# Small factors of a graph network kernel moved into PSUM, and the last layer's own rows added in seven pieces

**Trace summary.** One profiled execution on the slowest core, in us unless ns is written; L12 is line 12 of the kernel. 1 busy time (PEld: TensorE's weight loads), 2 busy tenths in 40 slices (PEclk: granted clock), 3 DMA queues, 4 the chain that ended last, 5 costly groups with the idle time before them and its releaser, 6 DMA issues.

```text
span 2331.5 us, 11794 instructions
## 1 busy us (share of the span) xinstructions
PE 807.0 (35%) x2563; PEld 411.2 (18%) x2563; DVE 1359.9 (58%) x1883; ACT 350.6 (15%) x456; POOL 1414.5 (61%) x1261
## 2 busy tenths in 40 slices
PE   9619999501001610000017777750001880000000
PEld 2104555201001200000003333320000660000000
DVE  9918888683112159944979999999804541290000
ACT  0044665300000001200020000001100550010000
POOL 7836777788777785873047775000872077457776
PEclk9859999755555755555555555555555895555555
DMA  3193444510000021001022211001001100100010
GB/s 101 53 399 110 124 126 133 187 71 8 2 14 5 13 64 54 15 11 61 0 82 45 48 41 42 20 8 43 20 13 60 47 15 12 63 18 25 25 29 15
DMA packets 74628, 129.57 MB, mean 56 GB/s; under 512 B 32542, under 2 KB 57759, under 8 KB 72167
## 3 DMA queue, kind: packets, MB, share of 16 engines
q1 hardware_dynamic: 24214, 69.63, 7.9%
q0 software_dynamic: 40064, 18.67, 5.8%
q10 hardware_dynamic: 10320, 40.98, 4.9%
HBM read 61.47 MB, written 57.58 MB: 51 GB/s over the span
## 4 chain that ended last, share of the span: by engine, by line
POOL 45%; DVE 20%; issue 18%; DMA 8%; PE 6%; ACT 1%; DVEq 1%; SPq 0%; POOLq 0%; ACTq 0%; PEldq 0%
POOL bufG L655 9%; POOL ring_rows L620 9%; POOL out L632 7%; POOL xd L642 6%; POOL landing L660 6%; PE ps L739 4%; POOL cand_feeders L655 4%; DVE bufB L2058 3%; DMA xs<-in_x 2%; DVE bufN L2070 2%; POOL messages L660 1%; DVE bufB L1378 1%; PE ps L936 1%; DMA ring_rows<-xd 1%; POOL short_slots L660 1%
## 5 line engine op out<-in xcount | busy, mean ns | idle before, releaser
L655 POOL DMA_INDIRECT bufG<-edge_table,x_src_i x138 | 204.4, 1481 | 359.7 <-DMA edge_table<-xd 217.1
L903 PE MATMUL ps<-w2c_sb,bufN 65*128 65x384 f32 x392 | 266.2, 864 | 151.0 <-DVEq L2069 80.2
L642 POOL DMA_INDIRECT xd<-in_x,dst_i x196 | 263.1, 1342 | 62.0 <-issue 59.1
L620 POOL DMA_INDIRECT ring_rows<-edge_table,ring_idx x196 | 191.1, 975 | 175.9 <-DMA ring_idx<-src_slot_i 115.4
L632 POOL DMA_INDIRECT out<-ring_rows,ring_idx x196 | 202.2, 1032 | 105.4 <-issue 57.8
L620 POOL DMA_INDIRECT ring_rows<-node_records,ring_idx x196 | 198.0, 1010 | 100.3 <-issue 61.4
L903 PEld LDWEIGHTS ps<-w2c_sb,bufN 65*128 65x128 f32 x392 | 124.7, 331 | 291.5 <-issue 180.4
L1467 DVE TENSOR_TENSOR xs<-xs,bufG 128x1344 f32<-128x1344 f32 (+1 forms) x15 | 22.0, 1465 | 259.0 <-DMA bufG<-landing 257.7
L660 POOL DMA_INDIRECT landing<-bufG,x_own_i x138 | 133.9, 970 | 42.1 <-issue 42.1
L820 PE MATMUL ps<-bufB,link_f 128*128 128x32 f32 x10 | 3.2, 411 | 404.5 <-DVEq L1539 310.2
L2070 DVE TENSOR_REDUCE bufN<-bufB 128x64 f32<-128x1024 f32 x98 | 117.0, 1205 | 0.0
(11 more groups left out here) (451 smaller groups left out, 2190.7 us busy)
## 6 DMA issues: line engine op xcount, KB each, us to landing
bufB<-in_x ACTq DMA_DIRECT2D x27, 512.0 KB
out<-bufB ACTq DMA_DIRECT2D x25, 512.0 KB
edge_table<-xd SPq DMA_DIRECT2D x12, 672.0 KB, 3.0
bufG<-landing SPq DMA_DIRECT2D x12, 672.0 KB, 6.0
node_records<-bufA SPq DMA_DIRECT2D x4, 1700.0 KB, 9.8
node_records<-bufG SPq DMA_DIRECT2D x4, 1700.0 KB, 9.9
bufN<-in_wt_cols ACTq DMA_DIRECT2D x30, 224.0 KB, 3.5
bufG<-in_x SPq DMA_DIRECT2D x4, 1600.0 KB, 12.7
```

The lines of the kernel that those rows point to most:

```text
L620: pool.indirect_dma_start(ring_rows[:, h, c * width:(c + 1) * width], None, table, bass.IndirectOffsetOnAxis(ap=ring_idx[:, h, c:c + 1], a ...
L642: pool.indirect_dma_start(xd[:, c, :], None, x[0:NR, :], bass.IndirectOffsetOnAxis(ap=dst_i[:, c:c + 1], axis=0)).then_inc(xd_landed if c ...
L655: pool.indirect_dma_start(dest(c), None, table, bass.IndirectOffsetOnAxis(ap=idx[:, c:c + 1], axis=0)).then_inc(landed, 16)
L903: mm(ps[:, k % 6, 0:R_DIM], hid[s][:, c * P:(c + 1) * P], w2c_sb[:], start=True, stop=True).then_inc(r_ready, 1)
```

**Starting point.**

| what | us |
|---|---|
| time, median of 3 runs | 2332.02 |
| profiled execution, its time | 2333.28 |
| its span | 2331.5 |
| POOL busy | 1414.5 |
| VectorE (DVE) busy | 1359.9 |
| first gather to first scatter of the second layer (line 655 to 660) | 934.19 to 1018.04 |
| the same, fourth layer, first convolution | 1634.54 to 1710.43 |
| the same, fourth layer, second convolution | 1870.21 to 1956.93 |
| VectorE's wait for `bufG<-landing` ahead of line 1467, all three | 257.7 |
| first scatter to the output (line 632) | 2059.84 |

**Reference program.**

```
x = layernorm(x + L0(x, src, dst))           # 10 steps of APPNP
x = layernorm(x + L1(x, attn_w, src, dst))   # attention over the edges of a node
x = layernorm(x + L2(x, edge_weight, ...))   # an equivariant convolution
x = layernorm(x + L3(x, W1, b1, W2, b2))     # two GCN convolutions with self loops
layernorm(x) = (x - mean(x)) / sqrt(var(x) + 1e-5)      # over the 32 features
gcn: agg[dst] += dinv[src] * dinv[dst] * h[src];  out = agg + b
```

**Change tried.** Means, reciprocal deviations, the leaf mask, and copies of `dinv_d`, `dinv_s` and of one attention row lie in PSUM. The scaling by 1.1 is folded into the centring, and the copy of `xs` to `bufN` into its output. In the last layer the bias is added to `xd` first and the product with `dinv_d` squared is taken and added in seven pieces. The last sums write their product to PSUM.

```diff
+        ln_mean = ps[:, 6, 0:T]
+        ln_rstd = lambda c: ps[:, 4 + c % 2, 64 * c:64 * c + part(c).stop - part(c).start]
+        leaf, dinv_ps, attn_ps = ps[:, 5, 0:T], ps[:, 4, 0:T], ps[:, 4, 256:256 + D]
+        out_s, out_d = ps[:, 0, 0:T], ps[:, 0, 256:256 + T]
...
-                    link(V.tensor_reduce(lnv[:, cols], yc, AX.X, ALU.add))
-                    link(V.tensor_scalar(lnv[:, cols], lnv[:, cols], 1.0 / D, None, ALU.mult))
-                    V.tensor_tensor(yc, yc, lnv[:, cols].unsqueeze(2).to_broadcast([P, w, D]), ALU.subtract).then_inc(centered, 1)
+                    link(V.tensor_reduce(ln_mean[:, cols], oc, AX.X, ALU.add))
+                    link(V.tensor_scalar(ln_mean[:, cols], ln_mean[:, cols], (by or 1.0) / D, None, ALU.mult))
+                    mean_c = ln_mean[:, cols].unsqueeze(2).to_broadcast([P, w, D])
+                    if by is None:
+                        V.tensor_tensor(yc, oc, mean_c, ALU.subtract).then_inc(centered, 1)
+                    else:
+                        V.scalar_tensor_tensor(out=yc, in0=oc, scalar=by, in1=mean_c,
+                                               op0=ALU.mult, op1=ALU.subtract).then_inc(centered, 1)
...
-                    ins = V.tensor_tensor(yc, yc, lnw[:, cols].unsqueeze(2).to_broadcast(
+                    ins = V.tensor_tensor(yc, yc, ln_rstd(c).unsqueeze(2).to_broadcast(
...
-                link(V.tensor_scalar(leaf[:], act[:], -1.0, 1.0, ALU.mult, ALU.add))
-                link(V.tensor_tensor(xs[:], xs[:], bj(leaf[:]), ALU.mult))
+                link(V.tensor_scalar(leaf, act[:], -1.0, 1.0, ALU.mult, ALU.add))
+                link(V.tensor_tensor(xs[:], xs[:], bj(leaf), ALU.mult))
...
-            link(V.tensor_scalar(flat(xs[:]), flat(xs[:]), 1.1, None, ALU.mult))
-            layer_norm(xs[:], A_jd)
+            layer_norm(xs[:], A_jd, by=1.1)
             leaves_only()
-            link(V.tensor_copy(bufN[:], flat(xs[:])))
-            layer_norm(N_jd, A_jd)
-
-            link(V.tensor_tensor(A_jd, xd[:], attn_sb[:, 1, :].unsqueeze(1).to_broadcast([P, T, D]), ALU.mult))
+            layer_norm(N_jd, A_jd, of=xs[:])
+
+            link(V.tensor_copy(attn_ps, attn_sb[:, 1, :]))
+            link(V.tensor_tensor(A_jd, xd[:], attn_ps.unsqueeze(1).to_broadcast([P, T, D]), ALU.mult))
...
-            link(V.tensor_tensor(N_jd, xd[:], bj(dinv_d[:]), ALU.mult))
+            link(V.tensor_copy(dinv_ps, dinv_d[:]))
+            link(V.tensor_tensor(N_jd, xd[:], bj(dinv_ps), ALU.mult))
+            link(V.tensor_tensor(ta[:], dinv_d[:], dinv_d[:], ALU.mult))
...
-            dve.wait_ge(table_stored, 16 * (1 + PARTS * 4))
-            link(V.tensor_tensor(N_jd, N_jd, bj(dinv_d[:]), ALU.mult))
-            link(V.tensor_tensor(N_jd, N_jd, bj(dinv_d[:]), ALU.mult))
-            link(V.tensor_tensor(N_jd, N_jd, gb2_row[:].unsqueeze(1).to_broadcast([P, T, D]), ALU.add))
-            link(V.tensor_tensor(xd[:], xd[:], N_jd, ALU.add))
-            dve.wait_ge(m_x, 1 + 2 * (T // 28))
+            dve.wait_ge(table_stored, 16 * (1 + PARTS * 3))
+            link(V.tensor_tensor(xd[:], xd[:], gb2_row[:].unsqueeze(1).to_broadcast([P, T, D]), ALU.add))
+            for k in range(M):
+                cols = slice(28 * k, 28 * (k + 1))
+                dve.wait_ge(m_x, k + 2)
+                link(V.tensor_tensor(A_jd[:, cols], N_jd[:, cols], ta[:, cols].unsqueeze(2).to_broadcast([P, 28, D]),
+                                     ALU.mult))
+                link(V.tensor_tensor(xd[:, cols], xd[:, cols], A_jd[:, cols], ALU.add))
+            dve.wait_ge(m_x, 1 + 2 * M)
             leaves_only()
+            link(V.tensor_copy(out_s, dinv_s[:]))
+            link(V.tensor_copy(out_d, dinv_d[:]))
...
-                last_part_sum(2)
+                last_part_sum(2, out_s)
...
-                    short_step(V.tensor_tensor(G_jd[:, cols], part_dj(bufA[:], c).rearrange("p d j -> p j d"),
-                                               dinv_d[:, cols].unsqueeze(2).to_broadcast([P, w, D]), ALU.mult))
-                    short_step(V.tensor_tensor(xd[:, cols], xd[:, cols], G_jd[:, cols], ALU.add))
+                    step_ps = flat(ps[:, 1:4, :])[:, 0:w * D].rearrange("p (j d) -> p j d", d=D)
+                    short_step(V.tensor_tensor(step_ps, part_dj(bufA[:], c).rearrange("p d j -> p j d"),
+                                               out_d[:, cols].unsqueeze(2).to_broadcast([P, w, D]), ALU.mult))
+                    short_step(V.tensor_tensor(xd[:, cols], xd[:, cols], step_ps, ALU.add))
```

More of the change, by code:

```diff
@@ L201, in gnn_kernel @@
         lnw = sb("lnw", [P, T])
-        leaf = sb("leaf", [P, T])
         longest = sb("longest", [P, 1])
@@ L1068, in rstd @@
                 def rstd(c):
-                    v = lnw[:, part(c)]
+                    v = ln_rstd(c)
                     act_e.wait_ge(var_ready, n + c + 1)
@@ L1385, in _, with layer_norm @@
             norms = [0]
-            def layer_norm(y, tmp, signal=None, before=None, in_turn=False, mean=True):
+            def layer_norm(y, tmp, signal=None, before=None, in_turn=False, mean=True, of=None, by=None):
                 n = PARTS * norms[0]
@@ L1400, in center @@
                     yc = y[:, cols]
+                    oc = yc if of is None else of[:, cols]
                     w = cols.stop - cols.start
-                    link(V.tensor_reduce(lnv[:, cols], yc, AX.X, ALU.add))
-                    link(V.tensor_scalar(lnv[:, cols], lnv[:, cols], 1.0 / D, None, ALU.mult))
-                    V.tensor_tensor(yc, yc, lnv[:, cols].unsqueeze(2).to_broadcast([P, w, D]), ALU.subtract).then_inc(centered, 1)
+                    link(V.tensor_reduce(ln_mean[:, cols], oc, AX.X, ALU.add))
[6 more added lines that the diff above has]
+                                               op0=ALU.mult, op1=ALU.subtract).then_inc(centered, 1)
                 def variance(c):
@@ L1408, in variance @@
                     dve.wait_ge(squared, n + c + 1)
-                    V.tensor_reduce(lnw[:, cols], tmp[:, cols], AX.X, ALU.add).then_inc(var_ready, 1)
+                    V.tensor_reduce(ln_rstd(c), tmp[:, cols], AX.X, ALU.add).then_inc(var_ready, 1)
                 def scale(c):
@@ L1514, in part_marks, with part_sum @@
                     short_step(V.memset(marks[:, :, 0:1], 0.0))
-            def part_sum(l, c):
+            def part_sum(l, c, by):
                 cols = add_rows(l, c)
@@ L1521, in part_sum @@
                 short_step(V.tensor_tensor(part_dj(bufA[:], c), turned(xs[:, cols, :]),
-                                           dinv_s[:, cols].unsqueeze(1).to_broadcast([P, D, w]), ALU.mult))
+                                           by[:, cols].unsqueeze(1).to_broadcast([P, D, w]), ALU.mult))
                 a = bufA[:, part(c, D)]
@@ L1533, in part_carry, with last_part_sum @@
                 short_step(V.tensor_tensor(a, a, run_room, ALU.add))
-            def last_part_sum(l):
-                part_sum(l, PARTS - 1)
+            def last_part_sum(l, by):
+                part_sum(l, PARTS - 1, by)
                 n_carry[0] += 1
@@ L2098, in _ @@
                 part_marks()
-                last_part_sum(1)
+                last_part_sum(1, dinv_s)
                 summed = 0
@@ L2104, in _ @@
                     if c < PARTS - 1:
-                        part_sum(1, c)
+                        part_sum(1, c, dinv_s)
                     part_carry(c)
@@ L2132, in variance @@
                 dve.wait_ge(squared, n + c + 1)
-                V.tensor_reduce(lnw[:, part(c)], G_jd[:, part(c)], AX.X, ALU.add).then_inc(var_ready, 1)
+                V.tensor_reduce(ln_rstd(c), G_jd[:, part(c)], AX.X, ALU.add).then_inc(var_ready, 1)
             def scale(c):
@@ L2137, in scale @@
                 dve.wait_ge(rstd_ready, n + c + 1)
-                V.tensor_tensor(xd[:, cols], xd[:, cols], lnw[:, cols].unsqueeze(2).to_broadcast(
+                V.tensor_tensor(xd[:, cols], xd[:, cols], ln_rstd(c).unsqueeze(2).to_broadcast(
                     [P, cols.stop - cols.start, D]), ALU.mult).then_inc(state_ready, 1)
             with dve.If(path < K2 + 1):
-                last_part_sum(2)
+                last_part_sum(2, out_s)
                 for c in range(PARTS):
@@ L2146, in _ @@
                     if c < PARTS - 1:
-                        part_sum(2, c)
+                        part_sum(2, c, out_s)
                     if c:
```

**Estimate beforehand.** Where the change acts, POOL issuing indirect DMAs one after the other was taken as the bound, with VectorE waiting for rows. 2332 - 72 (gathers) - 6 (output scatters) = 2254 us, range 2246 to 2266.

**Outcome.** Run time went down by 3.4%.

The kernel takes 2252.3 us (median of 4 runs, 2250.75 to 2253.48) against 2332.07 us (median of 4 runs) for the kernel before on the same chip: a ratio of 0.9656, 95% interval 0.9644 to 0.9667, or 80 us less. The profiled execution took 2252.2 us, its span is 2250.4.

The account below looks back on a forecast made before the run.

Parts of the forecast that it names:

- The main cause: At the indirect DMAs on the chain: VectorE instructions with two SBUF inputs hold POOL's issue, 10.41 us against 0.94.
- That issue was said to end only when the sum did: POOL's indirect DMA beside a VectorE sum of two SBUF inputs: takes 10.41 us, ending only when that sum ends.
- 72 us back at the 138 gathers: At the 138 gathers, averaging 1.481 us against 0.94 undisturbed: 72 us come back, all on the chain.
- 75 us of excess: At the 138 gathers beside VectorE's norms, masks and products: 138 x 0.54 = 75 us too much.
- What stays: At the gathers: casts of the marks and a few short products stay, worth some 3 us.
- The four whole VectorE passes between the two convolutions of the last layer move ahead of the gathers: At the second convolution's gathers, first issue 7.32 us: four passes move into VectorE's wait for TensorE; no separate size given.
- 6 us back at the output scatters: At the 196 output scatters, 1.032 against about 0.97, 12 us in all: 6 us come back.
- the three instructions that were to let go of POOL: In the last sums: product, scaling and sum into xd free POOL; adding fetched rows and scan still hold it; 6 us.
- The removed scaling and copy themselves are hidden and bring nothing: At the scaling and copy removed from VectorE: their work is hidden, so removing them gains nothing.
- The way to a slower kernel: At some 30 norm passes: PSUM factor does not free POOL and adds 0.2 us each; 2338 us, chance of slower 0.02.

**Why the prediction was right, and where a step of it was wrong.**

The prediction was 2254 us, in a range of 2246 to 2266; the kernel took 2252.3.

- The main cause, said to be that VectorE instructions with two inputs in SBUF hold up POOL's indirect DMA issues on the chain: shown. With nothing but the factors put in PSUM the kernel took 2279.49 us against 2333.22; with the whole change but all factors in SBUF it took 2307.52 against 2334.67; with only the leaf mask, a factor of three VectorE passes, back in SBUF it took 2270.09 against 2252.3 with the mask in PSUM. Each of those passes took 6.69 us either way. The Trainium skill, page "SBUF — State Buffer", section "Who interferes with whom", says that a VectorE instruction with two SBUF inputs contends with a GpSimd instruction that reads SBUF, and one with at most one SBUF input, outside the two-port modes (which copies, casts and scalings can enter), does not. The traces agree with the first part if an indirect DMA's issue counts as reading SBUF, which no run here shows by itself: one took 10.41 us beside a sum of two SBUF inputs and 0.94 beside a product with one input in PSUM. The same section also has a `tensor_tensor` not stalling DMAs; for the issue of an indirect DMA these 10.41 us show that it did. That issue was said to end only when the sum did; it ended 0.71 us after it.
- 72 us back at the 138 gathers, from 75 us of excess less 3 that stay: measured 71.6, by their mean of 1481 ns before and 962 after. What stays, 138 x 0.02 = 3 us, is mostly at the casts of the segment marks (`contf`, from f32 to bf16), as said: gathers of 1.98, 2.01 and 1.32 us stand beside them.
- The four whole VectorE passes between the two convolutions of the last layer move ahead of the gathers: right. This alone gave 2310.0 us against 2333.22, and the stretch from the store of the table to the last scatter fell from 146.8 to 123.6 us.
- 6 us back at the output scatters: measured 6.7, by the stretch from the first scatter to the end (271.7 to 265.0 us), and 6.9 when the factors and the product of the last sums alone were put back in SBUF. One of the three instructions that were to let go of POOL, the sum into `xd`, brought nothing when it alone was freed: the stretch stayed at 271.9 us, in one run.
- "The removed scaling and copy themselves are hidden and bring nothing": this step was wrong. Their VectorE time is hidden, but such a pass from SBUF to SBUF, 3.43 us for 6272 elements, holds POOL too, although it has only one input: with the copy left in, a gather beside it took 4.02 us. With the factors in PSUM alone, which keeps both, the second layer's stretch was 121.2 us against 117.9 with the whole change; with both folded away and the factors in SBUF it was 141.3 against 144.3. So they are worth 3.0 to 3.3 us, nearly all of it the copy's: beside the scaling the first gather took 1.18 us. The casts above have one input too, so two inputs in SBUF are not the only thing that holds POOL. The total did not suffer, because the held gather was already counted in the 75 us of excess.
- The way to a slower kernel, that a broadcast factor in PSUM would not free POOL and would lengthen the norm's passes: did not happen. The centring pass of 1344 elements takes 1554 ns with the mean in PSUM and took 1558 without; the small scaling of the mean in place, 42 elements, took 213 ns before and 209 after.
- The other 2.7 us between the two profiled spans lie ahead of the second layer's gathers. They are put down to the spread of the runs: 3.1 us are there before the first instruction that differs between the kernels, and the trace with the last sums back in SBUF, whose code up to these gathers is that of the full change, reaches them 2.2 us later.

**What to carry to other kernels.**

When GpSimd's indirect DMAs are on the chain, look at the mean of one issue against its smallest: the longer ones here ended shortly after a VectorE instruction, and the total excess is the most that can be had. Putting the small operand of a two-input VectorE instruction (a mean, a mask, a row that is broadcast) in PSUM frees GpSimd at no cost to VectorE; whole-tile copies and scalings from SBUF to SBUF hold it as well and are better folded into a neighbour that reads PSUM. Where two big operands must both be in SBUF, move the instruction to a time when GpSimd has nothing to issue: four passes of 6.69 us, so moved (and two of their products made one), gave 23 us. The same look finds what this change left: the 196 gathers of `xd` in the first layer average 1341 ns after it (1342 before), one took 10.44 us beside a sum and one 12.88 beside a scan, each with two big inputs in SBUF. Some of these stand on the chain, and no run here tried to free them.

**What the runs showed of the hardware.**

- A held issue ends a nearly fixed time after the VectorE instruction. For instructions that had begun before the issue it is 0.71 to 0.88 us over all eight traces, nearly a whole issue of 0.94, as if the issue waited at its very start. With the mask in SBUF, for one, the pass ends at 1893.44 + 6.69 = 1900.13 and the gather at 1900.96. This holds for a scaling with one input too, which had begun 3.1 us before the issue: 0.81 us. For the copy, which began 0.47 us after the issue had, it is 0.12 us.
- A two-input pass that begins inside an issue did not hold that one: with the mask back in SBUF the second layer's mask pass began at 959.39, inside the gather before the one that was held (960.24, 6.66 us), and that gather (959.00) took 0.94 us like the others. The copy did hold an issue that had begun before it. What in the issue reads and what writes SBUF was not taken apart here.
- The section "Who interferes with whom" of the Trainium skill's page "SBUF — State Buffer" calls the shared ports an exclusive lock for which the loser waits, whichever engine that is. In these traces only POOL lost: VectorE's passes of 6272 elements took 6.69 us in the midst of POOL's issues and without them.
- Reductions from SBUF, with one input, held no issue: after the change the second layer's 46 gathers took 0.94 to 0.95 us each, beside all of them.
